# A deformable block's value transposes behind the fourth product bank, with ScalarE's order and two clearings moved

## The edit

Five things. The transposes of the values stand behind product k = 3 and no longer behind k = 2. In ScalarE's order within a step the row absolute, the values' copy and the row hat change their places. POOL clears VALT and YACC after its subtractions of the third parts. The last rectifier of the block is done by VectorE. The clearing of the column hats at the end is cut in other thirds, with the last copy of values behind the second part. SEED, y_done and the waits are bookkeeping for these.

```diff
 # POOL, ahead of the block
-            nc.gpsimd.memset(VALT[:, :, :, :], 0.0)
-            nc.gpsimd.memset(YACC[:, :], 0.0).then_inc(S0["y_zero"], 1)
             for j in range(STEPS):
                 pool.wait_ge(x_mid, j + 1)
                 tiles = slice(STEP * j, STEP * (j + 1))
                 nc.gpsimd.tensor_tensor(XP[:, tiles, :, 2 * XG:3 * XG], XREST[j % 2], XP[:, tiles, :, XG:2 * XG],
                                         ALU.subtract).then_inc(x_parts, 1)
+            nc.gpsimd.memset(VALT[:, :, :, :], 0.0)
+            nc.gpsimd.memset(YACC[:, :], 0.0).then_inc(S0["y_zero"], 1)
 # ACT, one step
                             absolute(1 - u, nfill, used, (0, 1))
+                            column_hat(1 - u, nfill, GROUPS[0])
+                            absolute(1 - u, nfill, used, (2, 3))
+                            values(event0 + step * STEP, (b - 1) % B, 1)
                             row_absolute(nfill)
-                            column_hat(1 - u, nfill, GROUPS[0])
-                            values(event0 + step * STEP, (b - 1) % B, 1)
-                            absolute(1 - u, nfill, used, (2, 3))
+                            column_hat(1 - u, nfill, GROUPS[1])
+                            absolute(1 - u, nfill, used, (4,))
                             row_hat(nfill)
-                            absolute(1 - u, nfill, used, (4,))
-                            column_hat(1 - u, nfill, GROUPS[1])
                             absolute(1 - u, nfill, used, (5, 6))
                             column_hat(1 - u, nfill, GROUPS[2])
 # ACT, behind the last step
-                    third = FILL_COLS // 3
+                    ends = (0, FILL_COLS // 3, FILL_COLS // 2, FILL_COLS)
                     for k in range(3):
-                        part = HAT[:, FILL_COLS + k * third:FILL_COLS + (k + 1) * third]
+                        part = HAT[:, FILL_COLS + ends[k]:FILL_COLS + ends[k + 1]]
                         nc.scalar.activation(part, part, ACT.Copy, scale=0.0).then_inc(half_zero, 1)
-                        if k == 0:
+                        if k == 1:
                             values(event0 + TILES, B - 1, 1)
...
-            act.wait_ge(s["y_zero"], 2)
-            nc.scalar.activation(RES[:, EARLY:HW], YACC[:, RCOLS + EARLY:], ACT.Relu, bias=BIAS[:, 0:1]).then_inc(s["x_done"], 1)
 # DVE
+                dve.wait_ge(s["y_done"], y_end)
...
-            nc.vector.memset(TMASK[:, :], 0.0).then_inc(s["y_zero"], 1)
+            nc.vector.tensor_scalar(RES[:, EARLY:HW], YACC[:, RCOLS + EARLY:], BIAS[:, 0:1], 0.0,
+                                    ALU.add, ALU.max).then_inc(s["x_done"], 1)
 # PE, one tile
                                     products(u, t, b, rows, n0, (k,))
-                                    if k == K - 1:
+                                    if k == K:
                                         transposes(event, val00 + tile * 2, 1 - t)
```

More of the change, by code:

```diff
@@ L875, in sample @@
                 fills = dve.snap(far * ((NWIN - 1) * (STEPS + 1)) + (STEPS + 1))
+                y_end = dve.snap(far * ((NWIN - 1) * (ROUNDS + 1)) + (ROUNDS + 1 + SEED))
                 row_end, hat_end = dve.snap(fills * STEP + SEED), dve.snap(fills * len(GROUPS) + SEED)
```

## What the kernel has to compute

```python
x = x + _L0_conv_ref(_gn(x), ...)      # the block that is changed
x = x + _L1_conv_ref(_gn(x), ...)      # deformable, one group
x = x + _L2_conv_ref(_gn(x), ...)      # 3x3 convolution
x = x + _L3_conv_ref(_gn(x), ...)      # deformable, one group

# _L0_conv_ref, its end:
om = jnp.einsum('bchw,oc->bohw', z, om_w) + om_b[None, :, None, None]
# offset, mask from om
py = offset[:, :, :, 0] + ky + y       # [B, G=8, 9 taps, H, W]
px = offset[:, :, :, 1] + kx + x
val = _bilinear(fg, py, px) * mask[:, :, :, None]
out = jnp.einsum('bgtchw,goct->bgohw', val, wr) + dcn_b.reshape(1, G, CG, 1, 1)
feat_align = jax.nn.relu(out.reshape(B_, OUT_NC, H_, W_))
return feat_align + feat_arm
```

## Where the time went without the edit

| what | before |
|---|---|
| median of 3 runs | 514.33 us (514.3 to 518.36) |
| profiled execution, its own time / its span | 520.59 us / 518.7 us |
| busy over the span: PE, DVE, ACT, POOL | 457.8, 433.6, 412.2, 283.2 us |
| one round of block 1 (120.58 to 176.44 us) | 55.86 us: PE 52.70, PEld 48.45, DVE 49.36, ACT 51.27, POOL 34.65 us busy; clock 1.00 |
| PE idle before the transposes (L1255) | 0.32 and 0.55 us, alternating, ended by VAL L852 |
| ACT from the load of a chunk's weights (84.12) to its absolute (84.68) | 0.56 us |
| ACT column hat of 1024 columns (L538) | 1.14 us |
| ACT idle before the row absolute (L544) | 6.2 us in two rounds, ended by POOL L389 |
| POOL clears VALT, YACC (L366, L367) | 2.70 us from 14.55, 3.96 us from 17.20 |
| POOL gap ahead of its first row difference (L389, 47.75) | 4.73 us |
| last rectifier (ACT L668), DVE idle behind it | 0.50 us, 0.75 us |

### One profiled run, no edit

One profiled execution on the slowest core, in us unless ns is written; L12 is line 12 of the kernel. 1 busy time (PEld: TensorE's weight loads), 2 busy tenths in 40 slices (PEclk: granted clock), 3 DMA queues, 4 the chain that ended last, 5 costly groups with the idle time before them and its releaser, 6 DMA issues.

```text
span 518.7 us, 11256 instructions
## 1 busy us (share of the span) xinstructions
PE 457.8 (88%) x3349; PEld 391.8 (76%) x3349; DVE 433.6 (84%) x692; ACT 412.2 (79%) x550; POOL 283.2 (55%) x192
## 2 busy tenths in 40 slices
PE   1797799999999999999999799999995599999994
PEld 0594688888888889888887246999992136899993
DVE  4898588898999888888989875698999897589897
ACT  5386898999999898999899987878774188887871
POOL 6634656666566665666666400477881000187884
PEclk9799899999999999999999799999997889999998
DMA  5500000000000000000000000000000000000001
GB/s 139 123 3 1 1 1 3 1 0 0 0 0 0 0 0 0 0 0 0 0 0 0 2 1 1 1 0 1 0 0 1 1 0 1 1 1 0 0 1 41
DMA packets 3507, 4.21 MB, mean 8 GB/s; under 512 B 1769, under 2 KB 2732, under 8 KB 3482
## 3 DMA queue, kind: packets, MB, share of 16 engines
q1 hardware_dynamic: 2956, 3.41, 2.5%
q10 hardware_dynamic: 528, 0.52, 0.3%
HBM read 2.36 MB, written 0.52 MB: 6 GB/s over the span
## 4 chain that ended last, share of the span: by engine, by line
PE 62%; DVE 17%; issue 11%; ACT 5%; DVEq 2%; POOL 1%; DMA 1%; ACTq 0%; POOLq 0%
PE PB L1354 23%; PE PB L1248 17%; DVE VAL L852 5%; PE PB L1336 4%; PE PB L1190 4%; DVE PROD L840 4%; PE PB L1232 3%; PE PB L1320 3%; PE PB L1255 3%; PE PB L1419 1%; PE PB L1201 1%; PE PB L1264 1%; ACT HAT L683 1%; DVE XR L787 1%; DMA X<-in_x 1%
## 5 line engine op out<-in xcount | busy, mean ns | idle before, releaser
L1248 PE MATMUL PB<-ARENA,HAT 128*128 x1152 | 181.7, 300 | 0.4 <-issue 0.4
L1248 PEld LDWEIGHTS PB<-ARENA,HAT 128*128 128x128 f32 x1152 | 161.9, 190 | 2.8 <-issue 0.7
L840 DVE TENSOR_TENSOR PROD<-PB,ROWH 128x480 f32<-128x480 f32 x192 | 118.1, 652 | 27.0 <-PE PB L1248 22.0
L1354 PEld LDWEIGHTS PB<-ARENA,HAT 128*128 128x128 f32 x1152 | 128.8, 192 | 3.3 <-issue 3.3
L1354 PE MATMUL PB<-ARENA,HAT 128*128 x1152 | 129.1, 275 | 2.4 <-ACT ARENA L690 2.4
L683 ACT ACTIVATE HAT<-ROWH,PCONST 32x1152 f32<-32x1152 f32 x72 | 90.2, 1253 | 11.0 <-PE PB L1354 10.1
L530 ACT ACTIVATE HAT<-PB 128x512 f32<-128x512 f32 x153 | 86.0, 594 | 8.2 <-PE PB L1232 8.1
L406 POOL TENSOR_TENSOR PROD<-PROD 128x720 f32<-128x720 f32 x32 | 53.8, 1681 | 64.0 <-DVE PROD L840 64.0
L538 ACT ACTIVATE HAT<-HAT,PCONST 128x1024 f32<-128x1024 f32 x66 | 82.8, 1255 | 0.5
L852 DVE TENSOR_REDUCE VAL<-PROD 128x144 f32<-128x1440 f32 x64 | 78.8, 1273 | 4.6 <-DVE PROD L840 0.8
L1232 PE MATMUL PB<-ARENA,SELB 110*128 (+1 forms) x306 | 58.8, 273 | 3.7 <-ACT HAT L530 2.7
(11 more groups left out here) (159 smaller groups left out, 578.4 us busy)
## 6 DMA issues: line engine op xcount, KB each, us to landing
X<-in_x SPq DMA_DIRECT2D x1, 512.0 KB, 4.1
ARENA<-PROD SPq DMA_DIRECT2D x4, 128.0 KB, 2.8
out<-RES SPq DMA_DIRECT2D x1, 512.0 KB, 2.6
ROWD<-in_selb SPq DMA_DIRECT2D x1, 495.0 KB
TOGEN<-in_togen SPq DMA_DIRECT2D x1, 288.0 KB
WR<-in_wr SPq DMA_DIRECT2D x2, 144.0 KB, 2.3
ARENA<-RES ACTq DMA_DIRECT2D x2, 128.0 KB, 3.3
ARENA<-RES SPq DMA_DIRECT2D x2, 128.0 KB, 3.6
```

Of the source, the lines that this page charges most:

```text
L840: ins = nc.vector.tensor_tensor(prod.rearrange("p (m r w) -> p m r w", m=nb, w=w), z.rearrange("p (m r w) -> p m r w", m=nb, w=w), rowh.un ...
L1248: ins = nc.tensor.matmul(o, lhs, rhs, start=True, stop=True)
L1354: ins = nc.tensor.matmul(Z_BANK[j * 2 + k][:, (t - a) * R_COLS:(t - a + 1) * R_COLS].rearrange("p (y o) -> p y o", y=R_WIN), HATR[:, parit ...
```

## Forecast, written ahead of the run

The first deformable block, about 56 us per round, was taken to bound the kernel, its engines waiting for each other in turn. 514.3 - 5 (block) - 1 (ahead) - 0.5 (behind) = 507.8 us, range 502 to 514.

## On the chip

The kernel now needs 0.8% less time.

The changed kernel takes 514.63 us (median of 20 runs, 512.98 to 515.11). The ratio is 0.992, 95% interval 0.9899 to 0.994. Single executions of the kernel before lie for the most part either near 514 us or between 518 and 521, so that its median depends on how many fall to either side. For the same reason a ratio, which is an estimate over all runs, can differ from the quotient of the two medians.

What follows compares the result with a forecast made beforehand.

Steps and rivals of the forecast that it cites:

- I count 1 us net: Ahead of the block: freeing VectorE's SELB copy gives up to 2.5 us, the moved clearing may hold flag operations; net 1 us.
- Starting point: 514.3 us: Whole kernel: time of the kernel before, from which the predicted gains of 5, 1 and 0.5 us were subtracted.
- the block gives 5 us: First deformable block: a two-tile step takes 13.6 us against 13.7, a round 54.6 against about 56; four rounds give 5 us.
- the contraction: In the block's loop: its cost of 1 us a round now mostly falls into TensorE's stall of 1.3 us per step.
- the last rectifier on VectorE saves 0.5 us: Behind the block: the last rectifier on VectorE in place of ScalarE saves a handover, 0.5 us.
- The route to a loss: Block and ahead: later row hat 2 us, no contraction hidden 4 us, flags held 3 us: 515.5 us; chance of slower 0.07.

## Looking back

### Why the prediction was wrong

It forecast 507.8 us, in a range of 502 to 514, for a kernel at 514.3, thus 6.5 us less; measured were 514.63 us and, for the kernel before, 519.31, thus 4.7 us less (ratio 0.992, 0.9899 to 0.994). The direction was right. The time fell outside the range, and three terms of the sum and its starting point were off. From 507.8 us the starting point adds 5.0 us, the part ahead of the block takes 4.3 off, the block adds 1.8 and its end 2.9; the 1.4 us that are left to 514.63 are 0.3 behind the block and 1.1 by which the two medians lie closer together than the two profiled spans.

**The main cause of the gain is the moved clearing, ahead of the block.** In the profiles it brings the first product forward by 5.27 us (56.00 to 50.73), of the 5.8 us between the spans. The kernel before ran POOL's clearing of VALT beside VectorE's casts; one of them was held (3.97 us in place of 0.94), so the transposes of the feature map started 2.86 us later, and behind TensorE's 3.50 us of idle time they ran at a granted clock of 0.56 and not 1.00, which cost the other 2.4 us. With the clearing moved alone the first product came at 50.45 and the kernel took 514.91 us, 0.3 us over the whole change; with the clearing in its old place but behind VectorE's copy, at 50.34 and 514.67 us. With TensorE kept busy over the gap the transposes took 4.01 us in place of 6.48, though the casts stayed held. In the times this gain is blurred: the kernel before is near 514 us in some of its runs (3 of 20, 7 of 19, 6 of 13), and with the clearing moved alone the ratio to it is 0.9982 (0.9943 to 1.002). But no run of these two kernels is over 517.90 and none of the changed kernel over 515.11, while 33 of 52 runs of the kernel before are over 518. That its runs near 514 us are those without a held cast is likely and not shown.

**Step: "I count 1 us net" ahead of the block.** Of the three terms this one was off by most. The hold of the cast was named, with up to 2.5 us. Missed were the clock, worth as much again, and that VectorE's small flag operations would not be held in the clearing's new place (they kept 0.14 to 0.21 us). The term measured 5.3 us.

**Starting point: 514.3 us.** This was the middle of three runs, two near 514 and one at 518.4, while the profile at hand, whose durations made up the sum, was of a slower execution (520.6 us). A gain read from an execution near 519 us was subtracted from the time of those near 514.

**Step: the block gives 5 us.** It gave 3.2. The forecast was that ScalarE's new order makes TensorE wait once a step, ahead of chunk 7 of the nine chunks of distances, for ScalarE's absolute of chunk 5. A step of two tiles came out at 13.67 us, 13.6 forecast, and for the named reason: chunk 7 started 6.1 us behind chunk 3 (6.3 forecast); with ScalarE's row hat put behind that absolute, the stall went and the kernel took 508.9 us. Two errors inside nearly cancelled: the stall is 1.1 us and not 1.3, and the rest of a step 12.6 and not 12.3 us, a figure given without a working. With the stall gone a plain step still took 12.8 to 13.2 us, as other waits took its place. A round is 55.08 us and not 54.6, and the kernel before had 55.86. Of the 0.5 us too much, 0.3 are the four steps and 0.2 the contraction: 0.4 us of it stay in a round, as it takes 1.65 us of TensorE and only 1.1 to 1.25 are idle. Nor did the gain come in all four rounds alike: the last stretch, from the fourth contraction to the fifth, took 53.60 us after and 53.62 before.

**What the prediction treated as one thing is two, of opposite sign.** With the transposes moved and ScalarE's old order the kernel takes 509.63 us and a round 53.72. So the transposes' new place saves 2.1 us a round, and 7.8 us from the first product to the last contraction (229.83 to 222.08); ScalarE's new order gives back 1.4 a round, 4.5 us in all (226.59). What was expected of that kernel, 522 us, was wrong as well: the values' copy was to wait for the later transposes, and it waits no more there than with the new order (0.9 and 0.8 us in four steps). The other thirds of the clearing at the block's end are in both of these kernels, and no run has them alone.

**Step: the last rectifier on VectorE saves 0.5 us.** This step had the wrong sign. It cost 2.4 us (contraction to statistics 6.67 in place of 4.25): VectorE's operation on 256 columns took 3.11 us, beside POOL's clearing of the column hats. Put back on ScalarE, it took 0.51 us, the stretch 4.17, and the kernel 510.93 us. The prediction had just argued this very hold for the cast and did not look for it here, where the trace of before showed the clearing from 285.84 to 289.8, over the place of the new operation at 288.1.

**The route to a loss** (0.1 us more stall a step, contraction not hidden, flags held, 515.5 us) did not come about: a step was 0.07 us over the forecast, the contraction kept four tenths of its 1 us, and the flags were not held. Its terms also do not add up to 515.5 as they stand: 507.8 + 2 + 4 + 3 is 516.8. What did cost time, the hold at the block's end, was not in it.

The Trainium skill has the rule in its page "SBUF — State Buffer", section "Who interferes with whom": VectorE's copies, casts and scalar operations in a two-port mode and any GpSimd operation exclude each other, and whoever is first keeps the port pair for the whole instruction. The traces agree that the loser stands still, in both directions (YACC's clearing 3.96 us beside the copy, 1.16 alone). They differ in how long: VectorE's rectifier (279.66 to 282.77) outlasted the clearing that was running and two more behind it. The measurement decides: here a loser waited for a run of instructions.

### What to carry to other kernels

Before moving an elementwise operation to VectorE, or a clearing on POOL, look for what the other of the two does in the same microseconds: here casts and a rectifier were held by back-to-back clearings, 3.97 us for a cast that otherwise took 0.94 and 3.11 us for a rectifier of 256 columns, and TensorE, idle behind the held cast for 3.50 us, lost its clock too. Operations on one column were not held. When one diff moves a wait and reorders the engine beside it, test the two apart; here one was worth 7.8 us and the other took 4.5 back. And subtract a gain only from the time of executions like the one whose trace it was read from.

### What the runs showed of the hardware

- POOL's clearings and VectorE's casts followed one another in an order that changed between executions of the same code: at 13.9 us the cast into SELB lost to the clearings in one profile of the kernel before, and in another the two casts ahead of it had lost already, since 11.6 and 12.5 us. After the change the cast won, and POOL's clearing of a border (256 columns) took 3.33 us in place of 0.52.
- Not every operation of VectorE was held: beside the clearings of VALT and YACC in their new place (37.81 to 41.56 us), scalar operations, casts and copies of one column took 0.14 to 0.21 us and copies of 1024 columns out of PSUM 0.67 us, the same as in the kernel before with no clearing beside them.
- A held operation sat through several instructions of the other engine: the cast of 128 columns from 11.56 to 17.19 us through five clearings.
- TensorE's granted clock in the 32 transposes was 0.56 behind 3.50 us of idle time, 0.63 behind 4.78 us, and 1.00 behind 0.68 us. The Trainium skill ("TensorE: Matmul & The Clock Gate", section "What's actually happening") gives the two levels as 1.2 and 2.4 GHz; the traces agree, 6.48 against 3.95 us for the same 32 transposes, with a part of them at the higher level.
- From the statistics behind the block to the end of the span, code that no variant touches took 227.6 to 228.9 us in the profiles, so differences of up to 1.3 us between two spans say nothing of the block.
